# One pipeline over 16 tiles for two attention layers of a decoder block, with stacks transposed by DMA

### What is the reference?

```python
...
        def global_latent_attn(x, wq, w_kv_down, w_k_up, w_v_up, wo):
            q = split_heads(x @ wq, H)
            latent = x @ w_kv_down
            k = split_heads(latent @ w_k_up, KVH)
            v = split_heads(latent @ w_v_up, KVH)
            q, k = (rope(q, BASE_G), rope(k, BASE_G))
            q, k = (qk_norm(q), qk_norm(k))
            k, v = (repeat_kv(k), repeat_kv(v))
            i = jnp.arange(x.shape[1])
            causal = i[:, None] >= i[None, :]
            return merge_heads(sdpa(q, k, v, causal)) @ wo
...
        x = hidden
        x = x + global_latent_attn(rmsnorm(x, norm1_w), g_wq, g_kv_down, g_k_up, g_v_up, g_wo)
        x = x + local_gqa_attn(rmsnorm(x, norm2_w), l_wq, l_wk, l_wv, l_wo)
        return x
...
```

### Which lines change?

The two layers become one software pipeline of 19 steps and two steps of lead-in. In step s the global attention of tile s, the local attention of tile s - 3, the projection of layer 0 for tile s + 2 and the output product and the projection of layer 1 for tile s - 1 are interleaved on every engine, in eighths of a step. The rows are projected unscaled, and their root enters through the head norms and the values. The query and key stacks are transposed by DMA from SBUF into SBUF instead of on TensorE, and queries and local keys lie in rings of four tiles. The scores have two PSUM buffers instead of three. Roots come from a logarithm, an exponential and one Newton step on GpSimd. The diff, cut to its core (added lines, and the removed transposes last):

```diff
...
+AHEAD, AFTER, LOCAL = 2, 1, 3
+EIGHTHS = 8
+LAST_STEP = NT - 1 + LOCAL
...
+TILES = [(l, s - late) for s in range(NT + LOCAL) for l, late in ((0, 0), (1, LOCAL)) if is_tile(s - late)]
+TILE_NO = {tile: j for j, tile in enumerate(TILES)}
+UNITS = [(l, t, k, part) for l, t in TILES for k, part in
+         ([(k, WHOLE) for k in range(t // TB * TB, t + 1)] if l == 0 else [(t, WHOLE)] + [(t - 1, PART)] * (t % TB > 0))]
 HALVES = [(n, half) for n, (l, t, k, part) in enumerate(UNITS) for half in ((0, 1) if part == WHOLE else (0,))]
+GSLOTS, GBANKS = 4, 2
...
+MOMENTS = []
+for s in range(-AHEAD, LAST_STEP + 1):
+    own = [h for h, (n, half) in enumerate(HALVES) if UNITS[n][1] + LOCAL * UNITS[n][0] == s]
+    moments = max(len(own), EIGHTHS)
+    half_at = {i * moments // len(own): h for i, h in enumerate(own)}
+    eighth_at = {k * moments // EIGHTHS: k for k in range(EIGHTHS)}
+    MOMENTS += [(s, half_at.get(m), eighth_at.get(m)) for m in range(moments)]
+RING = 4
...
+        QT = [eb(f"QT{l}", [P, H // 2, RING * P], F16) for l in range(2)]
+        KT = [eb(f"KT{l}", [P, G, (RING if l else NT) * P], F16) for l in range(2)]
+        VF = [eb(f"VF{l}", [P, RING if l else NT, G, VC32]) for l in range(2)]
...
+            def turn_stacks(l, t):
+                sp.wait_ge(s_split[l], t + 1)
+                if t >= RING:
+                    sp.wait_ge(s_gscore, LAST_HALF[LAST_UNIT[l, t - RING + l]] + 1)
+                at = slice(t * P, t * P + P) if l == 0 else ring_of(t)
+                sp.dma_start(KT[l][:, :, at], stack_of(KS, l, t), transpose=True).then_inc(s_stacks[l][t % 2], 16)
+                sp.wait_ge(s_low[l], t + 1)
+                sp.dma_start(QT[l][:, :, ring_of(t)], stack_of(QS, l, t), transpose=True).then_inc(s_stacks[l][t % 2], 16)
+            for s, _, k in MOMENTS:
+                if k == 1 and is_tile(s - AFTER - 1):
+                    turn_stacks(1, s - AFTER - 1)
+                if k == 4 and is_tile(s + AHEAD):
+                    turn_stacks(0, s + AHEAD)
...
+            def row_variance(l, t):
+                pool.wait_ge(s_ssq[l], t + 1)
+                v = vv[:, l, t % 2, QKH:QKH + 1]
+                then_hnewton(pool.tensor_scalar(v, ssq[:, l, t:t + 1], 1.0 / D, EPS_RMS, ALU.mult, ALU.add))
+                pool.tensor_scalar(eps2[:, l, t % 2:t % 2 + 1], v, EPS_RMS, None, ALU.mult).then_inc(s_eps2[l], 1)
+            def rotate_pairs(l, t):
+                pool.wait_ge(s_raw[l], t + 1)
+                if t >= 2:
+                    pool.wait_ge(s_rot[l], t - 1)
+                rv = RAW[:, l, t % 2, 0:QKH * HD].rearrange("p (h d e) -> p h d e", h=QKH, e=2)
+                r2 = R2[:, l, t % 2].rearrange("p (h d e) -> p h d e", h=QKH, e=2)
+                sine = rope_sb[:, l, 1, t, :].rearrange("p (d e) -> p d e", e=2)
                 for e in range(2):
+                    last = pool.tensor_tensor(r2[:, :, :, e], rv[:, :, :, 1 - e],
+                                              sine[:, :, e].unsqueeze(1).to_broadcast([P, QKH, HD // 2]), ALU.mult)
+                last.then_inc(s_rot2[l], 1)
...
+            def head_roots(l, t):
+                one = lambda a: a[:, l, t % 2, :]
+                pool.wait_ge(s_hguess[l], 2 * t + 2)
+                then_hnewton(pool.tensor_tensor(one(sv), one(gv), one(gv), ALU.mult))
+                then_hnewton(pool.tensor_tensor(one(sv), one(sv), one(vv), ALU.mult))
+                then_hnewton(pool.tensor_scalar(one(sv), one(sv), -0.5, 1.5, ALU.mult, ALU.add))
+                pool.tensor_tensor(one(rn), one(sv), one(gv), ALU.mult).then_inc(s_hroot[l], 1)
+            def lower_queries(l, t):
+                pool.wait_ge(s_high[l], t + 1)
+                pool.tensor_tensor(QS[:, l, t % 2, :, 3, :], RN[:, l, t % 2, 0:D].rearrange("p (h d) -> p h d", h=H),
+                                   QS[:, l, t % 2, :, 0, :], ALU.subtract).then_inc(s_low[l], 1)
...
+            def raw_out(l, t):
+                act.wait_ge(s_proj[l], t + 1)
+                if t >= 2:
+                    act.wait_ge(s_vf[l], t - 1)
+                    act.wait_ge(s_rot2[l], t - 1)
+                act.copy(RAW[:, l, t % 2], ps_p)
+                act.activation(SQ[:, l, t % 2], ps_p[:, 0:QKH * HD], ACT.Square).then_inc(s_raw[l], 1)
+            def head_guesses(l, t):
+                act.wait_ge(s_vv[l], t + 1)
+                act.activation(lv[:, l, t % 2], vv[:, l, t % 2], ACT.Ln).then_inc(s_hguess[l], 1)
+                act.wait_ge(s_hguess[l], 2 * t + 1)
+                act.activation(gv[:, l, t % 2], lv[:, l, t % 2], ACT.Exp, scale=-0.5).then_inc(s_hguess[l], 1)
...
+            nc.scalar.preload_act_table_set("natural_log_exp_and_others")
             act.wait_ge(s_const, 1)
+            for s, half, k in MOMENTS:
+                if half is not None:
+                    exponentials(half)
+                if k == 0 and is_tile(s - AFTER - 1):
+                    head_guesses(1, s - AFTER - 1)
+                if k == 1 and is_tile(s + AHEAD):
+                    raw_out(0, s + AHEAD)
+                if k == 3 and is_tile(s + AHEAD):
+                    head_guesses(0, s + AHEAD)
+                if k == 6 and is_tile(s - AFTER):
+                    raw_out(1, s - AFTER)
...
+            def rows_out(l, t):
+                dve.wait_ge(s_xt[l], t + 1)
+                if t >= 2:
+                    dve.wait_ge(s_proj[l], t - 1)
+                dve.tensor_copy(XT[:, l, t % 2], ps_x).then_inc(s_xte[l], 1)
+            def square_sum(l, t):
+                rows = X1[:, t % 2, :] if l else X[:, t, :]
+                if t >= 2:
+                    dve.wait_ge(s_eps2[l], t - 1)
+                dve.tensor_tensor_reduce(SQX[:], rows, rows, 1.0, 0.0, ALU.mult, ALU.add, ssq[:, l, t:t + 1]).then_inc(s_ssq[l], 1)
+            def rotate(l, t):
+                heads = lambda a: a[:, l, t % 2, 0:QKH * HD].rearrange("p (h d) -> p h d", h=QKH)
+                dve.wait_ge(s_raw[l], t + 1)
+                dve.tensor_reduce(ss[:, l, t % 2], heads(SQ), AX.X, ALU.add).then_inc(s_hss[l], 1)
+                dve.tensor_tensor(heads(R1), heads(RAW), rope_sb[:, l, 0, t, :].unsqueeze(1).to_broadcast([P, QKH, HD]),
+                                  ALU.mult).then_inc(s_cos[l], 1)
+                dve.wait_ge(s_hss[l], t + 1)
+                dve.wait_ge(s_eps2[l], t + 1)
+                if t >= 2:
+                    dve.wait_ge(s_hroot[l], t - 1)
+                dve.tensor_scalar(vv[:, l, t % 2, 0:QKH], ss[:, l, t % 2], 1.0 / HD, eps2[:, l, t % 2:t % 2 + 1],
+                                  ALU.mult, ALU.add).then_inc(s_vv[l], 1)
+            def split(l, t):
+                a = t % 2
+                dve.wait_ge(s_rot2[l], t + 1)
+                dve.wait_ge(s_cos[l], t + 1)
+                dve.tensor_tensor(R1[:, l, a], R1[:, l, a], R2[:, l, a], ALU.add).then_inc(s_rot[l], 1)
+                dve.wait_ge(s_rot[l], t + 1)
+                dve.wait_ge(s_hroot[l], t + 1)
+                if t >= 2:
+                    dve.wait_ge(s_low[l], t - 1)
+                dve.tensor_tensor(RN[:, l, a].rearrange("p (h d) -> p h d", h=QKH), R1[:, l, a].rearrange("p (h d) -> p h d", h=QKH),
+                                  rn[:, l, a, 0:QKH].unsqueeze(2).to_broadcast([P, QKH, HD]), ALU.mult).then_inc(s_rn[l], 1)
+                if l and t >= RING:
+                    dve.wait_ge(s_gpv, LAST_UNIT[1, t - RING + 1] + 1)
+                dve.tensor_scalar(VF[l][:, t % RING if l else t, :, 0:HD], RAW[:, l, a, QKH * HD:QKV].rearrange("p (g d) -> p g d", g=G),
+                                  rn[:, l, a, QKH:QKH + 1], None, ALU.mult).then_inc(s_vf[l], 1)
+                q = RN[:, l, a, 0:D].rearrange("p (h d) -> p h d", h=H)
+                k = RN[:, l, a, D:QKH * HD].rearrange("p (g d) -> p g d", g=G)
+                k4 = KS[:, l, a].rearrange("p g (r c) d -> p g r c d", c=2)
+                if t >= 2:
+                    dve.wait_ge(s_stacks[l][a], STACKS * (t // 2))
+                dve.wait_ge(s_rn[l], t + 1)
+                dve.tensor_copy(QS[:, l, a, :, 0:2, :], q.unsqueeze(2).to_broadcast([P, H, 2, HD]))
+                dve.tensor_copy(k4[:, :, :, 0, :], k.unsqueeze(2).to_broadcast([P, G, 4, HD])).then_inc(s_high[l], 1)
+                dve.wait_ge(s_high[l], t + 1)
+                dve.tensor_tensor(QS[:, l, a, :, 2, :], q, QS[:, l, a, :, 0, :], ALU.subtract)
+                dve.tensor_tensor(k4[:, :, :, 1, :], k.unsqueeze(2).to_broadcast([P, G, 4, HD]), k4[:, :, :, 0, :],
+                                  ALU.subtract).then_inc(s_split[l], 1)
...
+            for s, half, k in MOMENTS:
+                if half is not None:
+                    n = HALVES[half][0]
+                    j = TILE_NO[UNITS[n][0:2]]
+                    if half == LAST_HALF[n]:
+                        if j and n == FIRST_UNIT[TILES[j]]:
+                            normalise_heads(j - 1)
+                        if n == LAST_UNIT[TILES[j]]:
```

(343 more changed lines are left out.)

375 lines of the change are left out of this document (95 added, 280 removed).

### Where does the old version spend its time?

One profiled execution on the slowest core, in us unless ns is written; L12 is line 12 of the kernel. 1 busy time (PEld: TensorE's weight loads), 2 busy tenths in 40 slices (PEclk: granted clock), 3 DMA queues, 4 the chain that ended last, 5 costly groups with the idle time before them and its releaser, 6 DMA issues.

```text
span 1108.5 us, 20020 instructions
## 1 busy us (share of the span) xinstructions
PE 898.2 (81%) x7560; PEld 689.3 (62%) x7584; DVE 631.3 (57%) x895; ACT 647.8 (58%) x913; POOL 299.7 (27%) x363
## 2 busy tenths in 40 slices
PE   4565999988666996788887239999999999999980
PEld 2443222226442334666665128999999999999970
DVE  3894101104794235776764477677676767767622
ACT  3366998985465662555554026657575665657523
POOL 1450000000454002333330031433434343433320
PEclk9797999999887998999998559999999999999995
DMA  7000000002000000000000355575766657576415
GB/s 232 1 0 1 1 1 1 1 1 76 1 0 1 1 2 1 1 21 1 20 2 20 100 227 195 176 243 177 233 192 211 213 184 234 177 245 184 133 19 161
DMA packets 38383, 102.23 MB, mean 92 GB/s; under 512 B 6699, under 2 KB 27768, under 8 KB 29496
## 3 DMA queue, kind: packets, MB, share of 16 engines
q1 hardware_dynamic: 29496, 89.40, 23.3%
q0 software_dynamic: 8832, 12.06, 5.9%
HBM read 89.00 MB, written 12.45 MB: 92 GB/s over the span
## 4 chain that ended last, share of the span: by engine, by line
PE 63%; ACT 11%; DVE 10%; issue 9%; POOL 3%; DMA 2%; ACTq 0%; SPq 0%; POOLq 0%; DVEq 0%
PE PS L1617 12%; PE PS L1619 12%; PE PS L1618 12%; PE PS L1399 5%; ACT RS L640 4%; PE PS L1372 3%; PE PS L1377 3%; PE PS L1521 3%; PE PS L1343 2%; POOL RS L454 2%; PE PS L1482 2%; ACT CPT L687 2%; PE PS L1531 2%; PE PS L1554 2%; PE PS L1406 1%
## 5 line engine op out<-in xcount | busy, mean ns | idle before, releaser
L1617 PE MATMUL PS<-XH,WH 128*128 128x256 f32 x736 | 212.2, 288 | 1.7 <-DVE XL L1253 1.4
L1619 PE MATMUL PS<-XH,WL 128*128 128x256 f32 x736 | 210.1, 285 | 0.0
L1618 PE MATMUL PS<-XL,WH 128*128 128x256 f32 x736 | 210.1, 285 | 0.0
L640 ACT ACTIVATE RS<-PS 128x1024 f32<-128x1024 f32 x190 | 183.1, 1032 | 32.9 <-PE PS L1399 20.0
L1249 DVE TENSOR_TENSOR WL<-RAWW,WH 128x2048 fp32r<-128x2048 f32 x69 | 157.8, 2288 | 28.1 <-ACT WH L771 28.1
L1617 PEld LDWEIGHTS PS<-XH,WH 128*128 128x128 f32 x736 | 143.0, 194 | 2.3 <-DVE XL L1253 1.8
L1618 PEld LDWEIGHTS PS<-XL,WH 128*128 128x128 f32 x736 | 143.2, 195 | 0.0
L1619 PEld LDWEIGHTS PS<-XH,WL 128*128 128x128 f32 x736 | 143.1, 194 | 0.0
L771 ACT CAST WH<-RAWW 128x2048 fp32r<-128x2048 f32 x69 | 131.1, 1900 | 16.4 <-DMA RAWW<-in_experts 16.4
L782 ACT ACTIVATE SG<-PS 128x512 f32<-128x512 f32 x92 | 55.1, 598 | 117.6 <-PE PS L1619 116.6
L1261 DVE TENSOR_TENSOR HF<-SG,PS 128x512 f32<-128x512 f32 x92 | 62.9, 683 | 86.0 <-ACT SG L782 86.0
(11 more groups left out here) (220 smaller groups left out, 1613.5 us busy)
## 6 DMA issues: line engine op xcount, KB each, us to landing
RAWW<-in_experts SPq DMA_DIRECT2D x69, 1024.0 KB, 5.0
X<-in_x SPq DMA_DIRECT2D x4, 512.0 KB, 5.5
OA<-in_x SPq DMA_DIRECT2D x4, 512.0 KB, 3.8
XD<-X SPq DMA_DIRECT2D x4, 512.0 KB, 2.9
YA<-X SPq DMA_DIRECT2D x4, 512.0 KB, 5.3
X<-YA SPq DMA_DIRECT2D x4, 512.0 KB, 5.4
out<-X SPq DMA_DIRECT2D x4, 512.0 KB, 2.9
XR<-XD,NOW POOLq DMA_INDIRECT x46, 4.3
```

What stands on the lines that cost most here:

```text
L640: act.activation(PF[:, n % GSLOTS], ps_s[:, n % GBANKS].rearrange("p e n -> p (e n)"), ACT.Exp, scale=SCALE).then_inc(s_gexp, 1)
L1617: pe.matmul(into, hs, hm, start=start, stop=False, skip_group_check=True)
L1618: pe.matmul(into, hs, lm, start=False, stop=False, skip_group_check=True)
L1619: return pe.matmul(into, ls, hm, start=False, stop=stop, skip_group_check=True)
```

### What were the times without the change?

| what | value |
|---|---|
| time, median of 3 runs | 1113.83 us (1112.22 to 1114.32) |
| profiled execution: time, span | 1110.35 us, 1108.5 us |
| TensorE busy, share of the span | 898.2 us, 81% |
| ScalarE | 647.8 us, 58% |
| VectorE | 631.3 us, 57% |
| GpSimd | 299.7 us, 27% |
| mean granted TensorE clock | 0.928 |

### What happened to the run time?

The edit cost 5.4% of the run time.

| what | before | after |
|---|---|---|
| time, median of 4 runs each | 1114.07 us | 1174.43 us (1171.69 to 1176.84) |
| profiled execution: time, span | 1110.35, 1108.5 us | 1171.69, 1169.8 us |
| end of the two layers in the trace | 419 us | 477 us |
| from there to the end | 689.5 us | 692.8 us |

The ratio is 1.054, 95% interval 1.0507 to 1.0573: the change makes the kernel slower by 60 us, nearly all of it lost in the two layers (58 us in the two profiled executions).

A forecast was written before the change was run, and what follows sets the result against it. Order, not one engine, was taken to bound the two layers. TensorE's 280 us, about 27 to fill, 15 to drain and 50 for imperfect overlap end the stage near 372 rather than 419: kernel 1067 us, range 1030 to 1105.

The forecast's parts named there:

- 50 us for imperfect overlap: Two layers' stage: 50 us added to the perfect overlap's 322, for early steps' chain and ScalarE and TensorE alternating.
- 42 to fill and drain the pipeline: Start and end of the two layers' pipeline: about 27 us to fill and 15 to drain.
- 280 us for TensorE: Two layers: TensorE keeps some 280 us of 323.9, once the query and key stack transposes leave it.
- the other engines: Two layers: ScalarE falls from 283.7 towards 226 us; VectorE takes an estimated 14 us a step.
- the item that the forecast named: VectorE's query split, 3.15 us for four tiles before; VectorE was to pay per tile what it paid per four.
- the way to slower: 64 transposing DMAs, unpriced: at 26 us waiting a step, stage ends near 465 us, kernel 1160; slower had chance 0.12.

### Why was the prediction wrong?

**The main cause is the order of ScalarE's queue.** The pipeline put 32 copies of projections and 32 pairs of small activations between the 190 exponentials, each at the place where its work falls due. ScalarE came to all 32 copies before TensorE had delivered the projection, and to 21 of the pairs before VectorE had delivered the variances. While it waited, finished scores lay behind the item; with two score buffers in PSUM TensorE soon had no bank to write to, and stood, in one place for copy, square and exponential, 1.83 us. Such waits for exponentials came to 75.3 us. With the copies alone one exponential later the kernel took 1141.39 us instead of 1174.43; with the two small activations later as well it took 1115.19, a ratio to the kernel before of 0.9996 (0.9977 to 1.0015), and the waits fell to 25.3 us. So the order of this one queue, changed alone, takes back the whole of the measured loss.

**Step that failed: 50 us for imperfect overlap.** The forecast ended the two layers at 372 us: 280 us of TensorE work, 42 to fill and drain the pipeline, and 50 for an overlap that is not perfect. The 50 had to hold all waits of TensorE in the full pipeline, its alternation with ScalarE included, which got no price of its own. The trace shows 90 us of idle time there (396 less 306 in the first row), and 46 in the first 36 and last 45 us, where the forecast had 42. With the queue reordered the full pipeline idles 52 us (second row), close to the 50:

```profile
36.00:432.00 396.00, 306.17 (x2039) 104.45 (x2056) 188.45 (x488) 207.33 (x299) 121.41 (x275) 0.91 0.16 29
...
36.00:375.00 339.00, 287.33 (x2038) 101.62 (x2054) 187.34 (x488) 208.56 (x299) 122.85 (x273) 0.95 0.18 34
```

(The window of the full pipeline and its length in us, the changed kernel first, the reordered one below; then the busy time of TensorE, its weight loads, VectorE, ScalarE and GpSimd, the granted clock, the share of the DMA engines and GB/s.) The diff showed the place of the copy right behind an exponential, and one score buffer fewer; what stands ahead of a ready exponential was not asked.

**Mis-sized: 280 us for TensorE.** It was 341, and 322 with the queue reordered. Of the 105 us by which the stage ended later than forecast, 61 are this and 44 idle time; the new order took back 19 and 38. Three things stand behind the 61:

- From 323.9 us the sum took off some 44 for the stack transposes (their two groups show 26.8 and 16.8). They overlapped with other products: without them TensorE is busy for 289 us in the trace before, not 280.
- The sum kept the old durations, but more of the work ran at TensorE's lower clock. Before the change no value product took over 618 ns, at a mean of 604. In the changed kernel the 560 of 704 that ran at the granted clock 1.00 still took 604, the 144 at 0.50 took 1029; the mean rose to 691. In stretches with a recorded clock of 0.50 TensorE worked 75 us in the changed kernel, 47 in the reordered one, and 6 before, stack transposes left out. Eight value products took 1.07 us at the one level and 1.94 at the other (shown below); from this I estimate that the clock is some 31 us of the 61, and 18 of the 42 that are left with the queue reordered.
- The rest, by this estimate some 21 and 15 us, is not settled.

So even the reordered kernel ends its two layers at 420 and not at 372: a dearer TensorE gives back what the overlap saved.

**Right in their totals: the other engines.** ScalarE was to fall towards 226 us and took 220.1; VectorE was to take 14 us a step, 224 in 16 steps, and took 216.3. Neither fills the 477 us. For VectorE the item that the forecast named went the other way (the query split fell from 25.2 to 13.6 us in all), so that its sum came near in part by luck.

**Right in its time, wrong in its reason: the way to slower.** The prediction feared the transposing DMAs, at 26 us a step, with an end at 1160 us. The time came out near that, but the DMAs landed in 2.4 us (keys) and 3.1 us (queries), four of them in a step of some 25 us. In the changed kernel TensorE waited 23.9 us for them in four places, at 25.6, 35.4, 439.1 and 461.0 us, all in the lead-in and the tail; how much of that is the transfer and how much the work ahead of it was not separated. The Trainium skill, "Advanced Engine Details and Errata", section "X-Bar Transpose (TRN2)", says that transposing DMAs are as fast as regular ones. The trace agrees: a query stack of 256 KB lands in 3.1 us, plain loads of 256 KB in 2.8 (rows) to 5.1 us (weights).

**Not settled:** where the rest of TensorE's dearer work comes from (smaller pieces are one candidate), and whether a third score buffer would bring the pipeline below the time of before. In the kernel before, the third buffer was worth 11 us (1125.77 us without it).

### What carries over to other kernels?

ScalarE's queue ran here as a list in order: an item that waited for another engine held back all that was ready behind it, in one place for 4.64 us with finished scores in PSUM. In a software pipeline, put such an item one ready piece of work later than where it falls due, and look in the trace for an engine that is half idle while another waits for it. When the forecast is a sum of busy times, check for each item in each queue what it waits for, and what ready work stands behind it.

### What did the runs show of the hardware?

In this stage idle gaps cost TensorE more than their length. Two windows of the changed kernel (length, busy time of each engine with its instructions, then the granted clock, the share of the DMA engines and GB/s), the first with TensorE at work before it, the second right behind waits of 1.83 and 1.25 us for exponentials:

```profile
264.41:265.40 0.99, 0.99 (x10) 0.15 (x8) 0.95 (x5) 0.92 (x1) 0.80 (x2) 1.00 0.00 0
...
274.30:276.20 1.90, 1.90 (x11) 0.23 (x9) 0.00 (x0) 0.00 (x0) 0.66 (x3) 0.50 0.00 0
```

The granted clock is 1.00 (2.4 GHz) in the first and 0.50 (1.2 GHz) in the second, and the value products of one unit, eight instructions of the same form, take 1.07 us at the one level and 1.94 at the other:

```profile
264.41 1.07 PE L1397 MATMUL PS<-PF,VF 128*32 128x512 f32 x8
...
271.76 0.39 PE L1374 MATMUL PS<-QT,KT 64*128 64x256 f16 x4 [1.83 <-ACT PF L646]
...
273.77 0.61 PE L1374 MATMUL PS<-QT,KT 64*128 64x256 f16 x4 [1.25 <-ACT PF L646]
274.31 1.94 PE L1397 MATMUL PS<-PF,VF 128*32 128x512 f32 x8
```

Behind a single wait of 1.83 us the score products still took 0.39 us; behind the second, of 1.25 us, they took 0.61. So this stage was slow twice: TensorE waited, and it worked at the lower level afterwards. With two thirds of the waits for exponentials gone, and nothing but the order of ScalarE's queue changed, TensorE's busy time in the same work fell from 341 to 322 us; from 36 us on, until the tail, the mean granted clock is 0.95 instead of 0.91. (The two windows from 0 both show 0.91: the changed kernel has no clock record before 40 us, which counts as 1.00, though its projection products there took 887 ns, as at the lower level.)
